# One product in place of three in the last segment sweep, and counts applied ahead of the relation products in the last node stage

**Profiler page.** One profiled execution on the slowest core, in us unless ns is written; L12 is line 12 of the kernel. 1 busy time (PEld: TensorE's weight loads), 2 busy tenths in 40 slices (PEclk: granted clock), 3 DMA queues, 4 the chain that ended last, 5 costly groups with the idle time before them and its releaser, 6 DMA issues. The chain is left out here.

```text
span 12272.0 us, 187916 instructions
## 1 busy us (share of the span) xinstructions
PE 7297.8 (59%) x35906; PEld 5687.9 (46%) x35907; DVE 5361.9 (44%) x19201; ACT 1794.6 (15%) x7568; POOL 8061.8 (66%) x8488
## 2 busy tenths in 40 slices
PE   4555555687777755555554444444666666677666
PEld 3555555555555555555554444443222322455543
DVE  6333333677777622222242222224444444444469
ACT  2212121111111111111110000001000000000023
POOL 5777777677777677777747777776777777311124
PEclk6555555677777755555556666665666556555569
DMA  3111111100000000000011111112333433333310
GB/s 79 33 32 33 32 33 32 15 7 7 7 7 7 11 13 13 13 13 13 13 22 26 26 26 26 26 26 55 118 116 117 118 116 118 112 102 102 101 40 8
DMA packets 560151, 556.48 MB, mean 45 GB/s; under 512 B 250345, under 2 KB 328765, under 8 KB 560080
## 3 DMA queue, kind: packets, MB, share of 16 engines
q0 software_dynamic: 258432, 170.62, 8.7%
q1 hardware_dynamic: 252302, 302.48, 7.7%
q10 hardware_dynamic: 49346, 82.57, 2.1%
HBM read 353.90 MB, written 201.10 MB: 45 GB/s over the span
## 5 line engine op out<-in xcount | busy, mean ns | idle before, releaser
L911 POOL DMA_INDIRECT p4msg<-table,p4idx x1563 | 1501.0, 960 | 588.2 <-issue 476.1
L911 POOL DMA_INDIRECT p2msg<-table16b,p2idx x1563 | 1500.4, 960 | 514.6 <-issue 475.4
L911 POOL DMA_INDIRECT p3msg<-table,p3idx x1563 | 1488.7, 952 | 530.2 <-issue 476.0
L911 POOL DMA_INDIRECT p1msg<-table,p1idx x1563 | 1495.5, 957 | 502.7 <-issue 476.1
L1552 POOL DMA_INDIRECT e_msg<-table_q,e_idx x1563 | 1497.6, 958 | 487.2 <-issue 476.0
L1022 PE MATMUL p1acc<-p1msg,p1hot 128*128 x4736 | 1047.2, 389 | 953.7 <-ACT p1msg L933 813.2
L1022 PE MATMUL p3acc<-p3msg,p3hot 128*128 x4736 | 1050.0, 402 | 940.5 <-ACT p3msg L933 940.5
L1022 PE MATMUL p4acc<-p4msg,p4hot 128*128 x4736 | 936.0, 384 | 1064.8 <-ACT p4msg L936 1063.5
L1022 PEld LDWEIGHTS p1acc<-p1msg,p1hot 128*128 128x128 f32 x4736 | 1024.7, 331 | 976.8 <-issue 976.8
L1022 PEld LDWEIGHTS p3acc<-p3msg,p3hot 128*128 128x128 f32 x4736 | 1024.7, 331 | 966.2 <-issue 966.2
L1022 PEld LDWEIGHTS p4acc<-p4msg,p4hot 128*128 128x128 f32 x4736 | 890.3, 292 | 1110.5 <-issue 1110.5
(11 more groups left out here) (458 smaller groups left out, 11247.7 us busy)
## 6 DMA issues: line engine op xcount, KB each, us to landing
segment_matrices<-e_seg SPq DMA_DIRECT2D x294, 256.0 KB, 2.2
f_seg<-segment_matrices ACTq DMA_DIRECT2D x294, 256.0 KB, 3.5
node_at_edge<-p1zeros SPq DMA_DIRECT2D x196, 256.0 KB
at_edge<-node_at_edge SPq DMA_DIRECT2D x196, 256.0 KB
messages<-hid SPq DMA_DIRECT2D x196, 256.0 KB, 2.3
f_hid<-messages SPq DMA_DIRECT2D x196, 256.0 KB
p1msg<-table,p1idx POOLq DMA_INDIRECT x1563
p2msg<-table16b,p2idx POOLq DMA_INDIRECT x1563
```

The source lines that it names most:

```text
L911: nc.gpsimd.indirect_dma_start(msg[:, k, u, 0:gathered], None, table, bass.IndirectOffsetOnAxis(idx[:, k, u:u + 1], 0)).then_inc(gathered_ ...
```

**Old kernel.**

| | before |
|---|---|
| time, median of 3 runs (us) | 12262.73 (12260.93 to 12297.08) |
| the profiled execution's own time (us) | 12273.92 |
| its span (us) | 12272.0 |
| mean granted clock | 0.598 |
| GpSimd busy (us, share) | 8061.8, 66% |
| TensorE matmul busy (us, share) | 7297.8, 59% |
| VectorE busy (us, share) | 5361.9, 44% |
| ScalarE busy (us, share) | 1794.6, 15% |

**Task.**

```python
# third layer: h is one row of 64 per edge
h = (h - mean) * rsqrt(var + BN_EPS) * gamma + beta
h = where(h >= 0, h, 0.3 * h)
x = layernorm(x + segment_sum(h, dst) / maximum(counts, 1))
# fourth layer: R = 9 relations, each in two directions; only the last of its 3 weight sets reaches the output
T = einsum('ne,reo->rno', x, weights[2])          # 18 products of 64 x 64
m = concatenate([T[rel, src] + biases[rel], T[rel + R, dst] + biases[rel + R]])
hidden = where(cnt > 0, segment_sum(m, concatenate([src, dst])) / maximum(cnt, 1), 0)
x = layernorm(x + hidden)
```

**Change tried.** In the sweep the three parts lie interleaved in one tile, as the upper halves of float32 words, and one product of 192 columns per segment tile takes all three, so that an item has 8 products. The accumulator, the rows taken from PSUM and the sums are three parts wide, and GpSimd adds the parts of a group in the node stage. VectorE works in place and writes the lowest part with a step of four bytes.

In the node stage the counts come first. They are split in three bfloat16 parts and turned; nine products per block spread a pair of count rows over the 128 partitions, and VectorE multiplies the turned node rows (both directions stacked on 128 partitions) by them, in three operations of 384 elements. Nine float32 products of 64 columns then sum over the relations in one PSUM accumulator, and three small ones add the biases. ScalarE takes the result, divided by the number of messages. The products by bfloat16 splits of the weights, the product tile, the halves on GpSimd and VectorE's reduction are gone. Some edge tiles are freed earlier to make room, and one edge tile uses another's memory.

```diff
-        w_rel = sb(root, "w_rel", [2 * D, 2 * R * D])
+        w_rel = sb(root, "w_rel", [2 * D, R * D])
...
-                    (w_rel[0:D, :].rearrange("i (r o) -> i r o", o=D), ins["L3_gnn_weights"][2].rearrange("r i o -> i r o")),
-                    (w_rel[D:2 * D, :].rearrange("i (r o) -> i r o", o=D), ins["L3_gnn_weights"][2].rearrange("r i o -> i r o"))]
+                    (w_rel[0:D, :].rearrange("i (r o) -> i r o", o=D), ins["L3_gnn_weights"][2][0:R].rearrange("r i o -> i r o")),
+                    (w_rel[D:2 * D, :].rearrange("i (r o) -> i r o", o=D), ins["L3_gnn_weights"][2][R:2 * R].rearrange("r i o -> i r o"))]
...
-        sums = sb(stat_ctx, "f_sums", [P, NB, D])
+        edge_ctx.close()
+        stat_ctx = ExitStack()
+        sums = sb(stat_ctx, "f_sums", [P, NB, 3 * D])
         with ExitStack() as c:
             seg = sb(c, "f_seg", [P, SWEEP_SLOTS, QT, P], bf16)
-            hid = sb(c, "f_hid", [P, SWEEP_SLOTS, QT * D])
-            moved = sb(c, "f_moved", [P, SWEEP_SLOTS, QT * D])
-            act_h = sb(c, "f_act", [P, SWEEP_SLOTS, QT * D])
-
-            low_part = sb(c, "f_low", [P, SWEEP_SLOTS, QT * D], bf16)
-            taken = sb(c, "f_taken", [P, SWEEP_SLOTS, D])
-            acc = [pb(c, f"f_acc{k}", [P, D]) for k in range(SWEEP_SLOTS)]
+            parts = sb(c, "f_parts", [P, SWEEP_SLOTS, 3, QT * D])
+            taken = sb(c, "f_taken", [P, SWEEP_SLOTS, 3 * D])
+            acc = [pb(c, f"f_acc{k}", [P, 3 * D]) for k in range(SWEEP_SLOTS)]
...
+            halves = parts[:].rearrange("p s m w -> p (s m w)").bitcast(bf16).rearrange(
+                "p (s m w two) -> p s m w two", s=SWEEP_SLOTS, m=3, two=2)
+
+            def upper_half(m, k):
+                return halves[:, k, m, :, 1]
...
                         dve.wait_ge(loaded[k], (i + 1) * 16)
-                        TT(moved[:, k, :].rearrange("p (j d) -> p j d", d=D), hid[:, k, :].rearrange("p (j d) -> p j d", d=D),
-                           shift_b[:, None, :].to_broadcast([P, QT, D]), ALU.add).then_inc(moved_ready, 1)
+                        here = parts[:, k, 1, :].rearrange("p (j d) -> p j d", d=D)
+                        TT(here, here, shift_b[:, None, :].to_broadcast([P, QT, D]), ALU.add).then_inc(moved_ready, 1)
 
                     def leaky(n, i, k, first):
                         dve.wait_ge(moved_ready, n + 1)
-                        V.scalar_tensor_tensor(act_h[:, k, :], moved[:, k, :], SLOPE, moved[:, k, :], ALU.mult, ALU.max).then_inc(leaky_ready, 1)
+                        V.scalar_tensor_tensor(parts[:, k, 0, :], parts[:, k, 1, :], SLOPE, parts[:, k, 1, :], ALU.mult, ALU.max).then_inc(leaky_ready, 1)
 
                     def rest(n, i, k, first):
                         dve.wait_ge(leaky_ready, n + 1)
-                        TT(moved[:, k, :], act_h[:, k, :], upper_half(act_h, k), ALU.subtract).then_inc(rest_ready, 1)
+                        TT(parts[:, k, 1, :], parts[:, k, 0, :], upper_half(0, k), ALU.subtract).then_inc(rest_ready, 1)
 
                     def low(n, i, k, first):
                         dve.wait_ge(rest_ready, n + 1)
-                        TT(low_part[:, k, :], moved[:, k, :], upper_half(moved, k), ALU.subtract).then_inc(low_ready, 1)
+                        TT(upper_half(2, k), parts[:, k, 1, :], upper_half(1, k), ALU.subtract).then_inc(low_ready, 1)
...
                         pe.wait_ge(low_ready, batches)
-                        parts = (upper_half_at(act_h, slot), upper_half_at(moved, slot),
-                                 low_part[:, bass.ds(slot, 1), :].rearrange("p z w -> p (z w)"))
+                        held = halves[:, bass.ds(slot, 1), :, :, 1].rearrange("p z m w -> p (z m) w")
                         for u in range(QT):
-                            for m, part in enumerate(parts):
-                                last = nc.tensor.matmul(acc[k][:], seg[:, k, u, :], part[:, u * D:(u + 1) * D],
-                                                        start=u == 0 and m == 0, stop=u == QT - 1 and m == 2)
+                            last = nc.tensor.matmul(acc[k][:], seg[:, k, u, :], held[:, :, u * D:(u + 1) * D],
+                                                    start=u == 0, stop=u == QT - 1)
                         last.then_inc(product_done, 1)
                     over_sweep_items(pe, [(0, add_up)])
...
+            count_part = sb(c, "n5count_part", [P, 2, GROUP, PARTS, 2 * R], bf16)
+            count_left = sb(c, "n5count_left", [P, GROUP, 2 * R])
+            x_twice = sb(c, "n5x_twice", [P, 2, GROUP, 2, D])
+            x_t = sb(c, "n5x_t", [P, 2, GROUP * P])
+            count_t = sb(c, "n5count_t", [CR, 2, GROUP * P], bf16)
+            scaled = sb(c, "n5scaled", [P, 2, R, P])
             ident_b = sb(c, "n5ident_b", [P, P], bf16)
-            pt = [pb(c, f"n5pt{m}", [2 * D, 8 * P], bf16) for m in range(2)]
-            po = [pb(c, f"n5po{k}", [P, 3, 512]) for k in range(2)]
...
+            is_rel = sb(c, "n5is_rel", [CR, 2, R])
+            pick = sb(c, "n5pick", [CR, R, 2, D], bf16)
+            bias = sb(c, "n5bias", [CR, D])
+            bias_part = sb(c, "n5bias_part", [CR, PARTS, D], bf16)
+            spread_ps = [pb(c, f"n5spread{t}", [P, 4, P]) for t in range(3)]
+            xt_ps = pb(c, "n5xt", [P, 2, 4 * P])
+            ct_ps = pb(c, "n5ct", [CR, 8 * P], bf16)
+            po = [pb(c, f"n5po{k}", [P, 512]) for k in range(2)]
...
+                            part = [rows_of_group(sums, g)[:, :, a * D:(a + 1) * D] for a in range(3)]
                             if not first:
-
+                                pool.wait_ge(taken, g - 1)
+                            settled(pool)
+                            ch(nc.gpsimd.tensor_tensor(y_sum[:, k, :, :], part[0], part[1], ALU.add))
+                            settled(pool)
+                            nc.gpsimd.tensor_tensor(y_sum[:, k, :, :], y_sum[:, k, :, :], part[2], ALU.add).then_inc(summed, 1)
+                            if not first:
                                 pool.wait_ge(turned, g - 1)
-                            nc.gpsimd.tensor_tensor(pairs[1][:, k, :, :].rearrange("p b (a d) -> p b a d", a=2),
-                                                    remainder[:, :, None, :].to_broadcast([P, GROUP, 2, D]),
-                                                    pairs[0][:, k, :, D:2 * D][:, :, None, :].to_broadcast([P, GROUP, 2, D]),
-                                                    ALU.subtract).then_inc(low_split, 1)
+                            settled(pool)
+                            held = [count_part[:, k, :, a, :] for a in range(PARTS)]
+                            ch(nc.gpsimd.tensor_copy(held[0], rows_of_group(counts, g)))
+                            settled(pool)
+                            ch(nc.gpsimd.tensor_tensor(count_left[:], rows_of_group(counts, g), held[0], ALU.subtract))
+                            settled(pool)
+                            ch(nc.gpsimd.tensor_copy(held[1], count_left[:]))
+                            settled(pool)
+                            ch(nc.gpsimd.tensor_tensor(count_left[:], count_left[:], held[1], ALU.subtract))
+                            settled(pool)
+                            nc.gpsimd.tensor_copy(held[2], count_left[:]).then_inc(split, 1)
...
+                    lay = chain_of(dve, laid)
+                    lay(V.tensor_copy(ident_b[:], ident[:]))
+                    rel = is_rel[:].rearrange("p a j -> p (a j)")
+                    lay(TT(rel, ident[0:CR, 0:2 * R], ident[0:CR, 2 * R:4 * R], ALU.add))
+                    lay(TT(rel, rel, ident[0:CR, 4 * R:6 * R], ALU.add))
+                    lay(V.tensor_copy(pick[:].rearrange("p j a e -> p a j e"), is_rel[:, :, :, None].to_broadcast([CR, 2, R, D])))
+                    dve.wait_ge(bias_loaded, 16 * PARTS)
+                    for a in range(PARTS):
+                        lay(V.tensor_copy(bias_part[:, a, :], bias[:]))
+                        lay(TT(bias[:], bias[:], bias_part[:, a, :], ALU.subtract))
...
-                    def reduce(g, k, b):
-                        dve.wait_ge(added, g * GROUP + b + 1)
-                        V.reduce_sum(y2[:, k, b, :], halved[:, (k + b) % 2, :, :].rearrange("p r o -> p o r"), AX.X).then_inc(relations, 1)
...
-                                    dve.wait_ge(added, n - 1)
-                                TT(prod[:, s, 0:2 * THIRD, :].rearrange("p (a r) o -> p a r o", a=2),
-                                   po[s][:, 0:2, 0:THIRD * D].rearrange("p a (r o) -> p a r o", o=D),
-                                   counts[:, bass.ds(n, 1), 0:2 * THIRD].rearrange("p z (a r) -> p (z a) r", a=2)[:, :, :, None].to_broadcast([P, 2, THIRD, D]),
-                                   ALU.mult).then_inc(mult_v, 1)
+                                for t in range(3):
+                                    dve.wait_ge(spread_done, 3 * n + t + 1)
```

(160 more changed lines are left out.)

97 lines of the change are left out of this document (10 added, 87 removed).

**Forecast.** TensorE was taken to bound the sweep and VectorE the node stage. From 12263 us, 455 less in the sweep and 30 less in the node stage gave about 11778 us; predicted 11775 us, range 11670 to 11910.

**Effect.** New time over old: 0.9615, so faster.

| | before | after |
|---|---|---|
| time, median of 4 runs (us) | 12261.83 (12253.85 to 12297.08) | 11795.38 (11784.6 to 11812.29) |
| ratio | | 0.9615, 95% interval 0.9594 to 0.9637 |
| span of the profiled execution (us) | 12272.0 | 11782.9 |
| start of the sweep's products (us) | 10544.2 | 10525.8 |
| last sweep, from the first product's start to the last one's (us) | 1258 | 686 |

The sweep gave 572 us and the node stage took 101 us back. The other 18 us of the 489 us between the two spans lie before the sweep, in stages whose operations the change leaves as they were (some tiles lie elsewhere there). They are smaller than the 43 us between the fastest and the slowest run of before.

The account below looks back on a forecast made before the run.

Parts of the forecast that it names:

- What bounds the sweep before: Sweep before: TensorE sets the pace, 3.19 us per item of 24 products, 29.5 us a turn, 42 turns, about 1258 us.
- standstill per turn: Sweep: TensorE stands still 7.19 us once per turn of seven items, with no release shown; assumed to stay after the change.
- Why a product was dear: Sweep after: 192 columns take 0.16 us at clock 0.50 if the 0.10 us weight load hides, 0.26 us if not.
- The sweep's term: Sweep: 1.7 us per item of 8 products, 19.1 us a turn, 800 us in all; gives back 455 us, 350 to 520.
- dearest item: Sweep after: upper end of the 1.5 to 2.3 us forecast per item of 8 products; 1.7 us was taken.
- What would bound the sweep next: Sweep after, at 800 us: VectorE's 525 us of work and DMA at 0.53 still fit below.
- The node stage's term: Node stage, about 470 us before: 3.9 us a block expected, 30 us less, anywhere from 90 less to 60 more.
- the price of a float32 product: Node stage, TensorE: nine float32 products a block at 0.17 to 0.34 us each, 1.6 to 3.1 us.
- twelve short bfloat16 products: Node stage, TensorE: 12 short products per block, some 1 us, besides the nine float32 ones.
- VectorE's relief: Node stage: with fewer operations per group VectorE falls from 4.2 to about 3.5 us a block.
- PSUM thirds handed back and forth between TensorE and VectorE: Node stage: single PSUM thirds pass between the two engines; named beside TensorE's products, with no size of its own.

**Why the time was right and two of its terms were not.**

The forecast was 11775 us with a range of 11670 to 11910, and 11795.38 us was measured, after 12261.83 us. That closeness is partly chance: the last sweep gave 117 us more than forecast, and the last node stage came out 131 us worse.

- **What bounds the sweep before: right.** It was said that TensorE's 24 products per item and a standstill per turn of seven items set the pace. With three products of 64 columns put back in place of each one of 192 and all else left as changed, the sweep went from 686 back to 1287 us and the time from 11795.38 to 12402.63 us. This is the main cause of the measured outcome: 16 products fewer per item are worth 600 us. Its 42 turns of 29.5 us make 1239 us and not the 1258 that it gave; a turn took 30.2 us, with a standstill of 8.3 us on average and not 7.2.
- **Why a product was dear: not seen.** The forecast put the price of a product down to its columns and to whether the weight load hides. A product of 64 columns took 124 ns because its operand's address came from a register. With a constant address 24 products and their 24 weight loads per item ran at 53 ns each at 1.2 GHz (granted clock 0.50) and at 29 ns at 2.4 GHz, and the sweep took 610 us. By the Trainium skill (TensorE: Matmul & The Clock Gate, Back-to-back issue gap) the gap from one product to the next is about N / 1.2 ns for N columns at the low clock, which is an estimate of 53 ns for 64 columns and 160 ns for 192. This trace agrees where the address is constant (53 ns) or the columns outlast it (160 ns for 192), and shows 124 ns for 64 columns from a register.
- **The sweep's term: right in kind, mis-sized.** Forecast were 1.7 us per item, 19.1 us per turn and a gain of 455 us (350 to 520). Measured were 1.23 us per item, 16.3 us per turn and 572 us, outside that range. The size that was off is the item: eight products at 0.16 us and more, where they come every 0.124 us, and 8 x 0.124 + 0.24 = 1.23 us. The higher granted clock of the changed sweep, 0.72 against 0.50, is not what made the difference: with 64 columns per product in place of 192 an item took 1.23 us at 0.50 as well. That the standstill per turn would stay was right (8.3 us on average before and after, from the gaps between products). The forecast's own dearest item of 2.3 us would have made the gain 280 us, less than its lower bound of 350.
- **What would bound the sweep next: right.** VectorE and DMA were said to fit below TensorE. With two thirds of the columns left out the sweep took 687 us and a turn 16.5 us, both as with 192 columns, and TensorE's gaps of over 0.5 us outside the standstills came to 4 us in the whole sweep, after 3 us. VectorE was busy 80% of the time and waited for loads, which wait for slots that TensorE's products free.
- **The node stage's term: wrong in sign.** Forecast were 3.9 us a block in place of 4.2 and 30 us less in all, at worst 60 more. From the first relation product to the last a block took 4.2 us before and 5.4 us after (532 us for 98 blocks), and the stage 101 us more. With the sweep left as before, the new node stage alone cost 108 us. The step that failed is the price of a float32 product. It was read from the row of another float32 product of the same shape (L1647: 1472 records, 253.8 us busy) as 0.17 us, busy time over count, to 0.34 us, the row's mean. That count has two records per product: 3136 in the whole trace for 196 x 8 = 1568 products. From start to start a record takes 213 ns at 1.2 GHz and 112 ns at 2.4 GHz, so a product takes 0.43 or 0.22 us. Nine take 3.8 us a block at 1.2 GHz, the level of 1582 of the stage's 1764 records, and not 1.6 to 3.1 us. The twelve short bfloat16 products per block, nine that spread the counts and three for the biases, were priced about right (9 at 107 ns and 3 at 50 ns are 1.1 us, some 1 us was forecast); the two transposes per block, 213 and 107 ns, were left out of the sum.
- **The clock in the node stage: not foreseen.** It was 0.89 before and 0.53 after. TensorE went from 66% busy to 99% busy, so its slower products no longer passed unseen behind VectorE. By the Trainium skill (TensorE: Matmul & The Clock Gate, What's actually happening) "the default state is throttled, and activity releases the throttle". Here the profile has TensorE at work for 99.9 of 100 us at a granted clock of 0.50, which does not agree, and the measurement decides. At 2.4 GHz the 1582 records would take 1582 x (213 - 112) ns = 160 us less, which is an estimate from the two paces and was not run.
- **VectorE's relief: right, and larger.** It was forecast as 0.7 us a block (from 4.2 to 3.5). VectorE was busy for 440.5 us of the stage before and 293.6 us after, so 1.5 us less a block. That brought nothing, since the stage was no longer VectorE's. With bfloat16 products in place of the nine float32 ones the stage took 328 us in place of 571, and the kernel 11572.61 us. That shows the float32 products as the cause of the loss.
- **PSUM thirds handed back and forth between TensorE and VectorE: no cost.** They were named as a risk. In the run with bfloat16 products the same hand-over ran in 328 us with VectorE busy 92%.

**What to carry to other kernels.**

Count the instructions whose operand address comes from a register, and price each by its own interval from start to start: merging three of them into one wider product gained 600 us here, and with a constant address in place of the register's the 24 products of before took 677 us less (in a run that left the messages out of the sums). An engine that is busy half of the time can still set the pace, so before a second engine is blamed, compare the length of a turn and not who is named in a wait. Before taking a price for a product from a row, divide the row's count by the products that the code issues. When work moves from one engine to another, price it at both clock levels, since the level of the old stage (0.89) need not be that of the new one (0.53).

**What the runs showed that was not expected.**

- A bfloat16 product of 64 columns with a weight load of 128 takes 124 ns with a register address (granted clock 0.50; 192 columns take the same 124 ns at 1.0), and 53 ns (0.50) or 29 ns (1.0) with a constant one. The weight load's own duration in the rows, 105 ns and 103 ns, does not bound it.
- TensorE's clock did not follow its busy time. In the sweep it was 0.72 with 192 columns per product and 0.50 with 64, with the engine busy 50% and 48% of the time, and with three times as many products of 64 columns from a constant address 0.74 at 48%. In the node stage it was 0.89 at 66% busy before, 0.53 at 99% after, and 0.50 to 0.55 at 77% with bfloat16 products. The cause was not settled.
- TensorE stands still for about 8.3 us once per turn of seven items, before and after, and for 7.7 us with the constant address. That is 41 x 8.3 = 340 us of the 686 us that the sweep now takes. No engine releases it, but the rows of TensorE's sequencer, which carry no busy time of the engine, show what lies in it. L1815 and L1817 load the slots and batch numbers of the next seven items into registers (times in ns: least, median, most):

```profile
L1815 PEldq FUSED_REGOPS  x294: 146/146/162, 10519.0 to 11199.3; - x147
...
L1815 PEldq TENSOR_LOAD <-item_sweep_slot x42: 1064/1703/1727, 10517.9 to 11195.8; - x42
...
L1817 PEldq FUSED_REGOPS  x294: 146/146/146, 10522.2 to 11203.1; - x147
...
L1817 PEldq TENSOR_LOAD <-item_batch x42: 1062/1701/1707, 10521.1 to 11199.7; - x42
```

In the standstill from 10865.80 to 10874.42 us these rows run from 10866.30 to 10873.97, 7.7 of 8.6 us: two loads of seven values each at 1.8 to 1.9 us, and 14 values at 0.28 us each. So the turn's register loads fill the standstill. What it would take without them was not run.
